# The order of ScalarE's work in the first gate, written anew around the second tile's layer norm

**Trace summary.** The page is one execution under the profiler, slowest core; times in us unless marked ns, Lnnn a source line. Parts: engine busy times, 40 slices in busy tenths (PEclk is TensorE's granted clock), DMA queues, the critical chain, the costliest instruction groups (busy, mean ns, idle before and its releaser), DMA issues.

```text
span 2342.5 us, 31916 instructions; the slowest of 8 cores (2326.6 to 2342.5 us)
## 1 busy us (share of the span) xinstructions
PE 2263.0 (97%) x9744; PEld 1856.6 (79%) x9744; DVE 1210.2 (52%) x1666; ACT 813.7 (35%) x1046; POOL 1719.3 (73%) x904
## 2 busy tenths in 40 slices
PE   5899999999999999999898999999999999999998
PEld 3678888788888888888776888888888888887877
DVE  5765444454444444446548654445444444545475
ACT  5642222222222222377246422232222222223860
POOL 6348987987898798745473588889889887985651
PEclk8999999999999999999877999999999999999999
DMA  6552332222223222454773432222223222226347
GB/s 182 145 141 91 98 100 74 90 85 82 96 90 99 72 99 82 130 158 144 227 242 116 144 117 72 90 92 89 72 91 108 72 91 102 79 72 206 111 140 227
DMA packets 94775, 270.62 MB, mean 116 GB/s; under 512 B 10512, under 2 KB 10640, under 8 KB 94608
## 3 DMA queue, kind: packets, MB, share of 16 engines
q1 hardware_dynamic: 80784, 243.40, 32.7%
q10 hardware_dynamic: 13824, 25.17, 3.1%
HBM read 234.98 MB, written 33.55 MB: 115 GB/s over the span
## 4 chain that ended last, share of the span: by engine, by line
PE 82%; ACT 4%; DVE 4%; DMA 3%; issue 3%; POOL 3%; SPq 1%; ACTq 0%; DVEq 0%; POOLq 0%
PE pg L656 25%; PE pg L658 25%; PE pg L722 16%; PE pg L725 16%; DMA wk<-ggD 1%; POOL bc L1119 1%; DMA wp<-wall 1%; POOL bx L1119 1%; DMA wk<-wall 0%; ACT bc L798 0%; DMA q<-pcD 0%; POOL wp L1107 0%; ACT wc L992 0%; DVE pg L1322 0%; DVE pg L1289 0%
## 5 line engine op out<-in xcount | busy, mean ns | idle before, releaser
L656 PE MATMUL pg<-q,bs 128*128 128x512 f32 x2272 | 892.9, 393 | 22.4 <-DVE q L1244 15.8
L658 PE MATMUL pg<-q,bs 128*128 128x512 f32 x2272 | 891.5, 392 | 0.0
L1119 POOL TENSOR_TENSOR bs<-wp,bs 128x1024 fp32r<-128x1024 f32 x156 | 377.7, 2429 | 210.8 <-ACT bs L798 210.7
L656 PEld LDWEIGHTS pg<-q,bs 128*128 128x128 f32 x2272 | 431.4, 190 | 118.2 <-issue 28.8
L658 PEld LDWEIGHTS pg<-q,bs 128*128 128x128 f32 x2272 | 431.6, 190 | 89.4
L1350 DVE SCALAR_TENSOR_TENSOR msk<-pg,selbd,sm 128x512 uint8<-128x512 f32 x192 | 144.1, 751 | 403.1 <-PE pg L658 402.7
L1119 POOL TENSOR_TENSOR bc<-wc,bc 128x1024 fp32r<-128x1024 f32 x128 | 307.6, 2403 | 56.6 <-ACT bc L798 56.6
L798 ACT ACTIVATE bs<-wp 128x1024 fp32r<-128x1024 f32 x156 | 164.9, 1058 | 526.2 <-POOL wp L1107 436.9
L798 ACT ACTIVATE bc<-wc 128x1024 fp32r<-128x1024 f32 x128 | 135.7, 1060 | 593.4 <-POOL wc L1132 511.7
L1107 POOL TENSOR_TENSOR wp<-wp 128x1024 f32<-128x1024 f32 x112 | 266.7, 2405 | 11.5 <-DMA wp<-wall 11.5
L1119 POOL TENSOR_TENSOR bx<-wc,bx 128x1024 fp32r<-128x1024 f32 (+1 forms) x128 | 233.3, 1846 | 0.0
(11 more groups left out here) (170 smaller groups left out, 3363.4 us busy)
## 6 DMA issues: line engine op xcount, KB each, us to landing
wp<-wall SPq DMA_DIRECT2D x200, 512.0 KB, 4.4
wc<-wall SPq DMA_DIRECT2D x128, 512.0 KB, 4.3
wk<-wall SPq DMA_DIRECT2D x24, 512.0 KB, 5.5
ggD<-wp ACTq DMA_DIRECT2D x32, 256.0 KB, 3.6
pcD<-sm SPq DMA_DIRECT2D x16, 512.0 KB, 3.9
gD<-sm ACTq DMA_DIRECT2D x32, 256.0 KB, 3.1
wk<-pcD SPq DMA_DIRECT2D x32, 256.0 KB, 6.3
wk<-ggD SPq DMA_DIRECT2D x32, 256.0 KB, 5.8
```

Source lines behind the costliest of these rows:

```text
L656: tensor.matmul(bank[:, :], w1[:, k * P:(k + 1) * P], x1, start=(k == 0), stop=False)
L658: return tensor.matmul(bank[:, :], w2[:, k * P:(k + 1) * P], x2, start=False, stop=(k == KC - 1))
L1119: gpsimd.tensor_tensor(two, src, f32(one), OP.subtract).then_inc(p_b2, 1)
```

**Timings so far.**

- Time, median of 3 runs: 2348.41 us (lowest 2347.61)
- The profiled execution: its time, its span on the slowest core: 2344.02 us, 2342.5 us
- Spans of the 8 cores: 2326.6 to 2342.5 us
- TensorE busy: 2263.0 us (97%)
- VectorE, ScalarE, GpSimd busy: 52%, 35%, 73%
- TensorE busy from 0 to 60 us, from 60 to 120 us: 31.87 us, 49.52 us
- TensorE busy from 1170 to 1230, from 1230 to 1290 us: 56.69 us, 51.51 us

**Computes.**

```python
xn = _layernorm(x)                                   # x: (8, 2048, 1024)
# recurrent branch
gate, xa = split(einsum('btc,ec->bte', xn, w_in))
xc = causal_conv(xa, w_conv) + b_conv                # 4 taps, per channel
forget, inp = split(einsum('bte,fe->btf', xc, w_gates) + b_gates)
alpha = exp(-8 * softplus(forget_base) * sigmoid(forget))
u = sqrt(1 - alpha**2 + 1e-6) * sigmoid(inp) * xc
h = scan(h_t = alpha_t * h_(t-1) + u_t)              # along time
s = einsum('bte,ce->btc', gelu(gate) * h, w_out)
# selected branch: of 8 linear maps, each output takes the one with the largest logit
g = silu(comp_outputs[argmax(logits)])
out = x + s * g
```

**Modification.** On ScalarE, the first 8 steps of the gate become a function of their own, `first_gate`. There the squares of the second tile stand closer together in the first half, the roundings of units 10 and 11 move from before the root to behind the evictions of units 5 and 6, and the pairs of chunks are each followed by the evictions of units 4, 5, 6 and 7 (before: the first pair by that of unit 5, the second by that of unit 6, the third by that of unit 7, with unit 4 ahead of the root). On TensorE four units of the second tile instead of three are worked chunk by chunk, and the averaging matmuls of the first half come one unit earlier. At the start all four first weights are rounded after VectorE's last partial sum and before the root (before: two earlier, two between the first chunks); GpSimd adds the second tile's chunks after the four remainders. In the layer norm of the third tile a rounding of weights is placed two chunks earlier.

```diff
-PREB = 3
+PREB = 4
@@ tensor
                     unit(u)
-                    if u == V0[h] + 5:
+                    if u == V0[h] + 4 + h:
                         ln_rows(2 * h + 1)
                 together(V0[h] + 8, PREB)
@@ scalar
-            def ln_step(h, v):
-                t = 2 * h + 1
-                if v < 4:
-                    ln_sq(t, *((0, 3), (3, 5), (5, 7), (7, 8))[v])
-                if v == 5:
-                    ln_rstd(t)
-                if 5 <= v < 9:
-                    ln_x1(t, 2 * (v - 5))
-                    ln_x1(t, 2 * (v - 5) + 1)
+            def first_gate(h):
+                v, t = V0[h], 2 * h + 1
+                split_b1(v + 4)
+                split_b1(v + 5)
+                if h == 0:
+                    ln_sq(t, 0, 4)
+                    evict_gelu(h, 0)
+                    split_b1(v + 6)
+                    ln_sq(t, 4, 6)
+                    evict_gelu(h, 1)
+                    split_b1(v + 7)
+                    ln_sq(t, 6, KC)
+                    evict_gelu(h, 2)
+                    evict_gelu(h, 3)
+                else:
+                    evict_gelu(h, 0)
+                    split_b1(v + 6)
+                    evict_gelu(h, 1)
+                    split_b1(v + 7)
+                    ln_sq(t, 0, 4)
+                    evict_gelu(h, 2)
+                    ln_sq(t, 4, 6)
+                    evict_gelu(h, 3)
+                    ln_sq(t, 6, KC)
+                split_b1(v + 8)
+                split_b1(v + 9)
+                ln_rstd(t)
+                for m in range(4, 8):
+                    ln_x1(t, 2 * m - 8)
+                    ln_x1(t, 2 * m - 7)
+                    evict_gelu(h, m)
+                    if m in (5, 6):
+                        split_b1(v + m + 5)
@@ scalar, start
             ln_sq(0, 0, KC)
-            split_b1(0)
-            split_b1(1)
+            scalar.wait_ge(v_s1, 2)
+            for u in range(NR):
+                split_b1(u)
             ln_rstd(0)
             for k in range(KC):
                 ln_x1(0, k)
-                if k < 2:
-                    split_b1(k + 2)
             for h in range(2):
-                for v in range(24):
+                first_gate(h)
+                for v in range(8, 24):
                     if v < 16:
-                        if v < NR // 2:
-                            split_b1(V0[h] + 2 * v + NR)
-                            split_b1(V0[h] + 2 * v + NR + 1)
-                        ln_step(h, v)
                         evict_gelu(h, v)
...
-                    if v in (2, 3):
-                        split_b1(V0[h] + 2 * v + NR)
-                        split_b1(V0[h] + 2 * v + NR + 1)
-                    elif 2 * NR <= v < 20:
+                    if v < 20:
                         split_b1(V0[h] + v + NR)
@@ scalar, third tile's layer norm
                     ln_rstd(2)
+                    for k in range(2):
+                        ln_x1(2, k)
                     split_b1(u + 6)
-                    for k in range(4):
+                    for k in range(2, KC):
                         ln_x1(2, k)
                     store_out(0, 6)
-                    for k in range(4, KC):
-                        ln_x1(2, k)
                     split_b1(u + 7)
@@ gpsimd
                 split_b2(u)
-                if u == 1:
-                    add_x(1, 1, 3)
-                elif u == 3:
-                    add_x(1, 3, KC)
+                if u == 3:
+                    add_x(1, 1, KC)
@@ vector
                         ln_var(2)
-                        ln_scale(2, 0, 4)
+                        ln_scale(2, 0, 2)
                     if h == 0 and m == 6:
-                        ln_scale(2, 4, KC)
+                        ln_scale(2, 2, KC)
```

**After the run.** The edit cost 0.8% of the run time.

The kernel became slower: 2370.13 us (median) against 2350.87 us for the kernel before, a ratio of 1.008 with a 95% interval of 1.006 to 1.0101. The prediction was 2347 us, range 2338 to 2354.

A forecast was written before the change was run, and what follows sets the result against it. TensorE, busy for 97% of the span, was taken to bound the kernel. The sum was 2 us won, 1 and 1 lost, some unrelated idle saved: 1 us faster, 2347 us, range 2338 to 2354.

The forecast's parts named there:

- TensorE bounds the kernel, and only its idle time around the two first gates can change: Whole kernel: TensorE is busy 97% of the span; only idle or new waits around the two first gates count.
- The second tile's statistics come 9 us earlier: First half, ScalarE: the root, begun at 65.82 us before, and the chunks after it start some 9 us earlier.
- The fourth bank is free near 78 us, so unit 11 ends where it did: First half, TensorE: unit 7's eviction frees the fourth bank near 78 us; most of the earlier statistics is given back.
- The prediction's count of matmuls left: First gate, TensorE when the last bank is free: 58 of 64 matmuls still to do, against 42 of 48 before.
- about 1 us lost: Second half: same shape as the first, third bank at 1240.32 us before, less to win; about 1 us lost.
- the 0.6 us that it calls a wait for a rounding: TensorE between 60 and 125 us in the kernel before: 0.6 us of idle, put down to a rounding.
- unrelated idle saved: Closing item of the sum: some idle saved elsewhere, with no place and no size of its own given.
- The start gains 2 us: Kernel start: all four roundings precede the normalisation, so stalls like the 1.13 us before 33.23 us go; about 2 us won.
- The averaging matmul waits 1 us for the squares: Second tile's statistics on TensorE: the matmul, placed earlier, also waits for the squares; about 1 us lost.
- The way to slower: Both halves: fourth-bank wait outlasts the won time, TensorE restarts at half clock, 3 us each, 2354 us; slower given 0.01.

**Why the prediction was wrong.**

**The main cause.** The kernel became slower because TensorE works four instead of three units of the second tile chunk by chunk, and not because of ScalarE's new order. With three units and all the rest of the change the kernel took 0.9995 of the time before (0.9971 to 1.0019), with the whole change 1.008; with four units put into the kernel before alone it took 1.0116. On cores at an undisturbed clock (a mean of 0.982 or more) that one line costs 14.5 us, measured both ways: the median span is 2325.2 us with three units and the rest of the change, 2339.7 with the whole change; 2343.9 with four units put into the kernel before, 2329.5 without. By where the limit is drawn the cost is 10 to 17 us, and all the rest of the change gains 2 to 4 us (4.3 with this limit), so those cores end about 10 us later. The gain of the rest is not clear of noise in the time.

**TensorE bounds the kernel, and only its idle time around the two first gates can change: right.** On core 5, whose mean clock was 0.988 before and 0.985 after, 9.5 of the 9.9 us that the stretch from the first chunk to unit 12 grew by in the first half are waits of TensorE.

**The second tile's statistics come 9 us earlier: right, a little less.** The root began at 57.71 us instead of 65.37 us on that core, and the first chunk's rounding moved by as much. Not all of it comes from the place of the two roundings, as the prediction had it: with the new start alone the root began at 62.38 us there, 3.0 of the 7.7 us.

**The fourth bank is free near 78 us, so unit 11 ends where it did: right in the mechanism, too small in the size.** TensorE got the fourth bank at 79.09 us, behind the eviction of unit 7, which waits for the last of the chunks on ScalarE. Unit 11 then ended at 95.2 us (the start of unit 12 less its wait) instead of 93.9 us. The prediction's count of matmuls left has a slip: before, when the third bank came, 44 of the 48 were left and not 42, and 60 to the end of unit 11, against its 58. In the second half the same sum was not carried through: there the first chunk's matmul moved only from 1234.78 to 1232.92 us, so too little paid for the bank, and unit 11 ended at 1260.1 us instead of 1255.3 us. The prediction's "about 1 us lost" was 4.8 us.

**The step that failed: unit 12 was left out of the sum.** The prediction followed TensorE to the end of unit 11 and stopped. The wait that comes next stood in its own rows: the 0.6 us that it calls a wait for a rounding is TensorE's wait for the remainder of unit 12's weights. Unit 12's rounded weights take the place of unit 8's, and unit 8 ends only with the last chunk. With three units in the group, unit 11 ran alone after it and hid the eviction of unit 8 (0.60 us), the rounding (1.06 us) and the remainder (2.35 us) of unit 12's weights. With four, nothing stands between: TensorE waits 3.75 us instead of 0.63 us in each half (in the first gate 3.74 or 3.75 us on all eight cores). It then restarts at half clock: from 98.99 us the matmuls start 0.43 us apart (1.2 GHz) for seven matmuls, then 0.23 us apart (2.4 GHz), some 1.4 us more. With three units put back the wait is 0.63 us again and unit 12 starts at 89.67 us instead of 98.99. What was expected to be even in the first half and 1 us in the second was thus a loss of 4.5 us and of 7.9 us at unit 12. On the other side of the sum, the 1 us of "unrelated idle saved" came from no row.

**On core 5 the first half's loss was absorbed, the second half's was not.** The 4.5 us at unit 12 were 2.7 us at 170 us and 0.3 us at 996 us, because waits that stood there anyway became shorter: that for the eviction of the convolution's input from 4.70 to 2.83 us, those for VectorE in the products after it from 3.7 to 1.4 us. The 7.9 us of the second half were 10.2 us at the end.

**The start gains 2 us: right as far as the runs can tell.** With the new start alone the kernel took 0.9971 of the time (0.9943 to 0.9998), 2.2 us on cores at the undisturbed clock, where the runs of the two kernels overlap (medians of 2326.0 to 2331.7 us with the start, 2326.1 to 2333.6 us without). In the whole change a part was given back at once: TensorE's wait for the first Gelu eviction, ahead of unit 4, was 0.76 us before, 1.15 to 2.04 us with the start alone and 2.13 to 3.06 us with the change. One thing was not counted: VectorE's sum of two tiles in SBUF had taken 2.23 to 2.81 us on the eight cores beside a GpSimd remainder, and takes 0.68 us now that the roundings, and so the remainders, start after it. The Trainium skill, "SBUF — State Buffer", section "Who interferes with whom", says that a VectorE instruction with two SBUF inputs contends with a GpSimd instruction that reads SBUF; the trace agrees, 2.81 us against 0.68 us on core 3.

**The averaging matmul waits 1 us for the squares: about right in the first half.** Its wait for VectorE there was 1.36 to 1.41 us before and 2.08 to 2.12 us after on six of the eight cores, 0.7 us more. On the two others it was 0.50 us, because unit 4 ahead of it had run in good part at half clock. In the second half its wait for GpSimd's sum was 2.35 us on core 5, 2.30 us before.

**The way to slower was named, with too small a price.** The prediction gave 2354 us for a bank wait that outlasts the gain. It had no term for unit 12's weights and none for the clock of a die. In the profiled execution all four cores of die 0 ran 154 instead of 178 matmuls in 40 us, at a granted clock of 0.81, between the levels of 1.2 and 2.4 GHz, from about 110 to 270 us, and the slowest of them set the time: 2368.6 us, where the slowest of die 1 took 2347.7. In the compared runs 22 of 48 cores had a mean clock under 0.982, against 27 of 136 with the kernel before, and their median span was 2354.8 us, 15.1 us above that of the others. One of them was the slowest core in five of the six runs with the change and in nine of the 17 before. That is the likely reason why the medians of all runs lie 19 us apart and not 10; no run shows it by itself.

**What stays open.** Why the lower clock is met more often was not found, and with six compared runs of the change chance is not ruled out. It is not the new start (6 of 72 cores with it alone), but with three units and the new order it is still 21 of 64, though the time is back at 0.9995 of the kernel before. It is also not settled how the 14.5 us divide between bank and weights. In the first gate the two waits are about equal: 3.0 to 3.1 us for the fourth bank, and 3.75 us instead of 0.63 us for the weights, 3.1 us more. With four units and the evictions closer together the fourth bank came 4.0 us earlier in the median of the eight cores and the undisturbed cores ended 4 to 5.5 us earlier, with the wait for the weights unchanged.

**What to carry to other kernels.**

A group of units worked chunk by chunk holds a bank and a weight buffer for each unit until its last chunk, so a wider group needs one more bank at its first chunk and leaves one unit fewer behind it to hide the next refill: follow the first unit after the group to its buffers before widening. An engine's early arrival is worth only what the last of its needs allows; if one of four evictions still stands behind the whole chain, that eviction sets the start. Work the sum for each repeat of a stage by itself: here, on one core, the first half arrived 5.4 us early and the second only 1.9 us.

**What was not expected of the hardware.**

A whole die showed a third clock between half and full: 0.81 granted on all four cores of die 0 for some 160 us, while all four cores of die 1 showed 1.00 with the same work from 120 to 160 us and from 180 to 260 us, and it ended at 270 us with matmuls running on without a break. The Trainium skill, "TensorE: Matmul & The Clock Gate", section "Seeing it yourself", tells of a current limit that takes a whole die to 13/16 of the clock while several of its cores are under load, and holds it while the load lasts. The trace agrees in the level (0.81) and in that it takes a whole die; it differs in that die 1 ran at 1.00 from 120 to 160 us under the same load, and that die 0 came back to 1.00 under load.
